# Projection and layernorm stage: layernorm scaling passes moved to ScalarE and GpSimd, input statistics issued one tile ahead

### Which function is being tuned?

```python
def _L0_attn_ref(x, ...):            # x is layernorm(input)
    ...                              # qkv, causal softmax attention with rpb bias -> o
    out = o @ proj_w.T + proj_b
    y = x + out
    return layernorm(y) * ln_g + ln_b
...
x = x + layernorm(_L0_attn_ref(layernorm(x), ...))
x = x + layernorm(_L0_ffn_ref(layernorm(x), w_gate, w_up, w_down))
```

### Which lines change?

The eviction of the transposes moves from VectorE to ScalarE. The scaling of each of the three layernorms moves from a VectorE subtract-and-multiply to a ScalarE activation with scale rs and bias -mean*rs, the bias made by one small VectorE operation. The multiply by g_bc and the add of b_bc move to GpSimd. The order per tile becomes: transposes and matmuls of tile qi, input statistics and scaling of tile qi+1, the rest of tile qi, load of x for tile qi+2; xn1 and its statistics get two buffers.

```diff
@@ -578,13 +578,17 @@
             wproj_bf = eB2(nc.sbuf_tensor("wproj_bf", [128, 8, D], BF16))
             o_fm = eB2(nc.sbuf_tensor("o_fm", [128, 8, 128], BF16))
             x_rld = eB2(nc.sbuf_tensor("x_rld", [128, 2, D], F32))
-            xn1 = eB2(nc.sbuf_tensor("xn1", [128, D], F32))
+            xn1 = eB2(nc.sbuf_tensor("xn1", [128, 2, D], F32))
             ybuf = eB2(nc.sbuf_tensor("ybuf", [128, D], F32))
             zbuf = eB2(nc.sbuf_tensor("zbuf", [128, D], F32))
             x1buf = eB2(nc.sbuf_tensor("x1buf", [128, 2, D], F32))
             st2 = eB2(nc.sbuf_tensor("st2", [128, 12], F32))
             mv2 = eB2(nc.sbuf_tensor("mv2", [128, 2], F32))
             rs2 = eB2(nc.sbuf_tensor("rs2", [128, 1], F32))
+            nb2 = eB2(nc.sbuf_tensor("nb2", [128, 1], F32))
+            mva = eB2(nc.sbuf_tensor("mva", [128, 2, 2], F32))
+            rsa = eB2(nc.sbuf_tensor("rsa", [128, 2], F32))
+            nba = eB2(nc.sbuf_tensor("nba", [128, 2], F32))
             g_bc = eB2(nc.sbuf_tensor("g_bc", [128, D], F32))
             b_bc = eB2(nc.sbuf_tensor("b_bc", [128, D], F32))
             pb_bc = eB2(nc.sbuf_tensor("pb_bc", [128, D], F32))
@@ -627,62 +631,96 @@
 
 
             tr2_ev = [0, 0]
-            pj_ev = [0, 0]
+            ypj = [0, 0]
             x1_st = [0, 0]
-            xr_used = [0, 0]
-            proj_mm = 0
-            for qi in range(NT):
+            x_free = [0, 0]
+            x_free_s = [0, 0]
+            s1_apply = [0, 0]
+            ytt = [0, 0]
+            zap = 0
+            x1ap = 0
+            ztt2 = 0
+            pm_box = [0]
+            d_x = [0, 0]
+
+            def b2_dma(qi):
                 par = qi % 2
-                P.wait("sync", vv, xr_used[par])
-                d_x = P.op("sync", lambda E, qi=qi, par=par: E.dma_start(
+                P.wait("sync", vv, x_free[par])
+                P.wait("sync", ss, x_free_s[par])
+                d_x[par] = P.op("sync", lambda E, qi=qi, par=par: E.dma_start(
                     out=x_rld[:, par, :], in_=x_in[qi * 128:(qi + 1) * 128, :]), sc_xr[par], 16)
+
+            def b2_s1(qi):
+                par = qi % 2
+                P.wait("vector", sc_xr[par], d_x[par])
+                if qi == 0:
+                    P.wait("vector", vv, bcd)
+                P.op("vector", lambda E, par=par: E.bn_stats(st2[:, 0:6], x_rld[:, par, 0:512]))
+                sb = P.op("vector", lambda E, par=par: E.bn_stats(st2[:, 6:12], x_rld[:, par, 512:1024]), vv)
+                P.wait("vector", vv, sb)
+                ag = P.op("vector", lambda E, par=par: E.bn_aggr(mva[:, par, :], st2[:]), vv)
+                P.wait("scalar", vv, ag)
+                lnx = P.op("scalar", lambda E, par=par: E.activation(
+                    rsa[:, par:par + 1], mva[:, par, 1:2], AF.Ln, bias=eps_sb[:], scale=1.0), ss)
+                P.wait("scalar", ss, lnx)
+                rr = P.op("scalar", lambda E, par=par: E.activation(
+                    rsa[:, par:par + 1], rsa[:, par:par + 1], AF.Exp, scale=-0.5), ss)
+                P.wait("vector", ss, rr)
+                nb = P.op("vector", lambda E, par=par: E.scalar_tensor_tensor(
+                    nba[:, par:par + 1], mva[:, par, 0:1], -1.0, rsa[:, par:par + 1],
+                    OP.mult, OP.mult), vv)
+                P.wait("scalar", vv, nb)
+                P.wait("scalar", vv, ytt[par])
+                s1_apply[par] = P.op("scalar", lambda E, par=par: E.activation(
+                    xn1[:, par, :], x_rld[:, par, :], AF.Identity,
+                    bias=nba[:, par:par + 1], scale=rsa[:, par:par + 1]), ss)
+                x_free_s[par] = s1_apply[par]
+
+            def b2_pe(qi):
                 P.wait("tensor", ss, b_end_ss)
                 for cg in range(2):
                     tpp = cg % 2
-                    P.wait("tensor", vv, tr2_ev[tpp])
-                    P.wait("vector", tt, proj_mm)
+                    P.wait("tensor", ss, tr2_ev[tpp])
+                    P.wait("scalar", tt, pm_box[0])
                     for c4 in range(4):
                         c = cg * 4 + c4
                         tp = P.op("tensor", lambda E, qi=qi, c=c, c4=c4, tpp=tpp: E.transpose(
                             ps_tr2[tpp][:, c4 * 128:(c4 + 1) * 128],
                             o_sb[:, qi, c * 128:(c + 1) * 128], id_bf[:]), tt)
-                    P.wait("vector", tt, tp)
-                    tr2_ev[tpp] = P.op("vector", lambda E, cg=cg, tpp=tpp: E.tensor_copy(
+                    P.wait("scalar", tt, tp)
+                    tr2_ev[tpp] = P.op("scalar", lambda E, cg=cg, tpp=tpp: E.activation(
                         o_fm[:].rearrange("p a b -> p (a b)")[:, cg * 512:(cg + 1) * 512],
-                        ps_tr2[tpp][:]), vv)
+                        ps_tr2[tpp][:], AF.Identity, scale=1.0), ss)
                 P.wait("tensor", gc_wp, d_wp)
-                P.wait("tensor", vv, max(tr2_ev))
+                P.wait("tensor", ss, max(tr2_ev))
+                mm = 0
                 for fh in range(2):
-                    P.wait("tensor", vv, pj_ev[fh])
+                    P.wait("tensor", vv, ypj[fh])
                     for kc in range(8):
                         mm = P.op("tensor", lambda E, fh=fh, kc=kc: E.matmul(
                             ps_pj[fh][:], o_fm[:, kc, :],
                             wproj_bf[:, kc, fh * 512:(fh + 1) * 512],
                             start=(kc == 0), stop=(kc == 7)), tt)
-                proj_mm = mm
-                P.wait("vector", sc_xr[par], d_x)
-                P.wait("vector", vv, bcd)
-                P.op("vector", lambda E, par=par: E.bn_stats(st2[:, 0:6], x_rld[:, par, 0:512]))
-                sb = P.op("vector", lambda E, par=par: E.bn_stats(st2[:, 6:12], x_rld[:, par, 512:1024]), vv)
-                P.wait("vector", vv, sb)
-                ag = P.op("vector", lambda E: E.bn_aggr(mv2[:], st2[:]), vv)
-                P.wait("scalar", vv, ag)
-                lnx = P.op("scalar", lambda E: E.activation(rs2[:], mv2[:, 1:2], AF.Ln, bias=eps_sb[:], scale=1.0), ss)
-                P.wait("scalar", ss, lnx)
-                rr = P.op("scalar", lambda E: E.activation(rs2[:], rs2[:], AF.Exp, scale=-0.5), ss)
-                P.wait("vector", ss, rr)
-                xn1d = P.op("vector", lambda E, par=par: E.tensor_scalar(
-                    xn1[:], x_rld[:, par, :], mv2[:, 0:1], rs2[:], OP.subtract, OP.mult), vv)
+                pm_box[0] = mm
+                return mm
+
+            def b2_s2(qi, mm):
+                nonlocal_ = {}
+                par = qi % 2
                 P.wait("vector", tt, mm)
+                P.wait("vector", ss, zap)
+                P.wait("vector", ss, s1_apply[par])
                 for fh in range(2):
-                    yb = P.op("vector", lambda E, fh=fh: E.scalar_tensor_tensor(
+                    st_ = P.op("vector", lambda E, fh=fh: E.scalar_tensor_tensor(
                         ybuf[:, fh * 512:(fh + 1) * 512], ps_pj[fh][:], 0.0,
                         pb_bc[:, fh * 512:(fh + 1) * 512], OP.add, OP.add), vv)
-                    P.wait("vector", vv, yb)
-                    pj_ev[fh] = P.op("vector", lambda E, fh=fh: E.tensor_tensor(
+                    P.wait("vector", vv, st_)
+                    yt = P.op("vector", lambda E, fh=fh, par=par: E.tensor_tensor(
                         ybuf[:, fh * 512:(fh + 1) * 512], ybuf[:, fh * 512:(fh + 1) * 512],
-                        xn1[:, fh * 512:(fh + 1) * 512], OP.add), vv)
-                P.wait("vector", vv, pj_ev[1])
+                        xn1[:, par, fh * 512:(fh + 1) * 512], OP.add), vv)
+                    ypj[fh] = yt
+                ytt[par] = yt
+                P.wait("vector", vv, yt)
                 P.op("vector", lambda E: E.bn_stats(st2[:, 0:6], ybuf[:, 0:512]))
                 sb = P.op("vector", lambda E: E.bn_stats(st2[:, 6:12], ybuf[:, 512:1024]), vv)
                 P.wait("vector", vv, sb)
@@ -692,13 +730,17 @@
                 P.wait("scalar", ss, lnx)
                 rr = P.op("scalar", lambda E: E.activation(rs2[:], rs2[:], AF.Exp, scale=-0.5), ss)
                 P.wait("vector", ss, rr)
-                zb = P.op("vector", lambda E: E.tensor_scalar(
-                    zbuf[:], ybuf[:], mv2[:, 0:1], rs2[:], OP.subtract, OP.mult), vv)
-                P.wait("vector", vv, zb)
-                zb = P.op("vector", lambda E: E.tensor_tensor(zbuf[:], zbuf[:], g_bc[:], OP.mult), vv)
-                P.wait("vector", vv, zb)
-                zb = P.op("vector", lambda E: E.tensor_tensor(zbuf[:], zbuf[:], b_bc[:], OP.add), vv)
-                P.wait("vector", vv, zb)
+                nb = P.op("vector", lambda E: E.scalar_tensor_tensor(
+                    nb2[:], mv2[:, 0:1], -1.0, rs2[:], OP.mult, OP.mult), vv)
+                P.wait("scalar", vv, nb)
+                P.wait("scalar", gg, ztt2)
+                zap_ = P.op("scalar", lambda E: E.activation(
```

(36 more changed lines are left out.)

### Where does the old version spend its time?

One profiled execution on the slowest core, in us unless ns is written; L12 is line 12 of the kernel. 1 busy time (PEld: TensorE's weight loads), 2 busy tenths in 40 slices (PEclk: granted clock), 3 DMA queues, 4 the chain that ended last, 5 costly groups with the idle time before them and its releaser, 6 DMA issues.

```text
span 2841.9 us, 28169 instructions; the slowest of 8 cores (2817.8 to 2841.9 us)
## 1 busy us (share of the span) xinstructions
PE 1763.3 (62%) x8702; PEld 685.2 (24%) x8702; DVE 1486.8 (52%) x2057; ACT 1039.3 (37%) x1331; POOL 74.4 (3%) x89
## 2 busy tenths in 40 slices
PE   2788587877887777423320003899899655555555
PEld 0333122222222222111100001344344222222222
DVE  5102466666666666566665555445544244444443
ACT  0230355555555554000002333333333154444443
POOL 0010000000000000000000000001000000000000
PEclk9999777777777787566665556999999876777767
DMA  4240332232322321211113121444543322222220
GB/s 113 38 47 13 79 85 76 71 83 61 85 69 61 85 68 38 67 45 55 49 45 111 44 96 43 149 168 165 198 168 115 123 82 89 89 89 89 89 89 30
DMA packets 83095, 238.44 MB, mean 84 GB/s; under 512 B 23427, under 2 KB 23555, under 8 KB 80902
## 3 DMA queue, kind: packets, MB, share of 16 engines
q1 hardware_dynamic: 48550, 167.88, 16.9%
q0 software_dynamic: 34400, 68.75, 10.2%
HBM read 204.70 MB, written 50.33 MB: 90 GB/s over the span
## 4 chain that ended last, share of the span: by engine, by line
PE 36%; DVE 28%; ACT 19%; issue 8%; DMA 8%; DVEq 1%; ACTq 0%; SPq 0%; POOLq 0%
PE ps_ws L388 7%; PE ps_g L938 6%; PE ps_st L499 6%; PE ps_u L942 5%; PE ps_qk L281 4%; ACT p_raw L506 3%; PE ps_o L534 3%; DVE p_sb L517 3%; DVE d_bfb L1034 3%; DVE xqgu_tm L1046 2%; DVE mpt L1014 2%; DMA x_rld<-x 2%; PE ps_v L312 2%; ACT xq_i32b L1029 2%; ACT d_bfb L1039 2%
## 5 line engine op out<-in xcount | busy, mean ns | idle before, releaser
L517 DVE TENSOR_TENSOR p_sb<-p_raw,e_sb 128x512 bf16<-128x512 f32 x640 | 404.3, 685 | 290.8 <-ACT p_raw L506 149.4
L506 ACT ACTIVATE p_raw<-ps_st,negmh 128x1024 f32<-128x1024 f32 x320 | 348.5, 1122 | 252.8 <-PE ps_o L534 149.3
L388 PE MATMUL ps_ws<-wabs,onec_f 128*1 128x512 f32 x384 | 274.8, 857 | 50.9 <-DVE wabs L376 46.6
L499 PE MATMUL ps_st<-q_sb,k_sb 64*128 64x512 bf16 x640 | 234.5, 454 | 98.4 <-ACT p_raw L506 92.2
L938 PE MATMUL ps_g<-wgq_sb,xq_fm 128*128 128x512 bf16 x1024 | 249.0, 387 | 44.4 <-DVE prod_sb L952 44.4
L1075 PE MATMUL ps_d<-wdq_sb,xqgu_fm 128*128 128x512 bf16 x1024 | 257.8, 419 | 14.9 <-ACT rs L1096 13.2
L942 PE MATMUL ps_u<-wuq_sb,xq_fm 128*128 128x512 bf16 x1024 | 242.6, 380 | 0.0
L658 PE MATMUL ps_pj<-wproj_bf,o_fm 128*128 128x512 bf16 x256 | 94.5, 549 | 233.7 <-DVE o_fm L650 229.9
L1060 PE MATMUL ps_t<-id_bf,xqgu_tm 128*128 128x128 bf16 x512 | 67.3, 301 | 243.1 <-DVE xqgu_tm L1046 225.2
L948 ACT ACTIVATE g_act<-ps_g,rsg 128x512 bf16<-128x512 f32 x128 | 87.8, 686 | 298.2 <-PE ps_u L942 292.4
L952 DVE TENSOR_TENSOR prod_sb<-g_act,ps_u 128x512 f32<-128x512 bf16 x128 | 86.9, 685 | 181.1 <-ACT g_act L948 169.9
(11 more groups left out here) (141 smaller groups left out, 1882.1 us busy)
## 6 DMA issues: line engine op xcount, KB each, us to landing
gu_scratch<-prod_sb SPq DMA_DIRECT2D x128, 256.0 KB, 2.4
gu_t<-gu_scratch SPq DMA_DIRECT2D x16, 2048.0 KB, 8.5
wchunk<-wgT SPq DMA_DIRECT2D x32, 512.0 KB, 4.5
wchunk<-wuT SPq DMA_DIRECT2D x32, 512.0 KB, 4.3
wchunk<-wdT SPq DMA_DIRECT2D x32, 512.0 KB, 4.0
x1t<-x_scratch SPq DMA_DIRECT2D x32, 512.0 KB, 7.9
wgf<-wgT POOLq DMA_DIRECT2D x16, 1024.0 KB, 7.5
wuf<-wuT POOLq DMA_DIRECT2D x16, 1024.0 KB, 9.0
```

Source lines behind the costliest of these rows:

```text
L388: mm = P.op("tensor", lambda E, f=f, u=u, upar=upar: E.matmul(ps_ws[:], onec_f32[:], wabs[:, upar, f * 512:(f + 1) * 512], start=(u % 32 = ...
L499: hh=hh, hc=hc: E.matmul(ps_st[m2][:, bi * 512:(bi + 1) * 512], k_sb[hh:hh + 64, hc, kc * 128:(kc + 1) * 128], q_sb[hh:hh + 64, hc, qd * 5 ...
L506: st_free[m2] = P.op("scalar", lambda E, m2=m2, m3=m3: E.activation(p_raw[:, m3, :], ps_st[m2][:], AF.Exp, bias=negmh[:], scale=1.0), ss)
L517: m3=m3: E.tensor_tensor(p_sb[:, m3, bi * 512:(bi + 1) * 512], p_raw[:, m3, bi * 512:(bi + 1) * 512], e_sb[:, par, off:off + 512], OP.mult ...
```

### How long did it take before?

| | |
|---|---|
| median of 3 runs | 2840.76 us (2835.62 to 2848.03) |
| the profiled execution's own time | 2843.39 us |
| its span on the slowest core (core 3) | 2841.9 us |
| spans of the cores | 2817.8 to 2841.9 us |
| busy: PE / DVE / ACT / POOL | 1763.3 / 1486.8 / 1039.3 / 74.4 us |
| projection stage, 1149 to 1500 us: PE / DVE / ACT / POOL busy | 101.2 / 221.4 / 23.9 / 0.0 us |

### What did the forecast say?

The prediction took one serial chain per projection tile, with an exposed load of x, as the bound. Terms of -0.5 + 0.6 + 0.5 + 2.5 = +3.1 us a tile, 50 us over 16 tiles, gave 2891 us, range 2866 to 2916.

### What happened to the run time?

Change in run time: +2.2%.

The changed kernel took 2898.94 us (median of 10 runs, 2894.55 to 2928.91), the kernel before 2841.03 us beside it: ratio 1.0216, 95% interval 1.0188 to 1.0244, slower by 53 to 69 us. It lies inside the range that was predicted.

What follows compares the result with a forecast made beforehand.

Steps and rivals of the forecast that it cites:

- The bound: Projection stage: each tile is one serial chain with a fresh 4.3 us wait for x; no engine sets the pace.
- GpSimd: Multiply and add by g_bc and b_bc per tile: 2.4 us each against VectorE's 1.23, +2.5 us with hand-overs.
- The scalings: Scaling zbuf and x1buf on ScalarE lengthens each tile's chain: +0.6 us for zbuf, +0.5 us for x1buf.
- The input path: From x1buf's scaling to the first read of ps_pj: load stays exposed, 8.8 us against 9.3, gaining about 0.5 us.
- TensorE's share: Behind x1buf's scaling: two ScalarE evictions (0.6 us each) and 7.0 us of matmuls give 8.5 us.
- The sum: Projection stage: -0.5 + 0.6 + 0.5 + 2.5 = +3.1 us a tile, 50 us over 16 tiles.
- The way to the other side: GpSimd no slower than VectorE's 1.23 us an operation, leaving 0.6 us a tile, about 2850 us; faster 0.04, same 0.07.

### Why was the prediction right?

The main cause of the measured +58 us (2841.0 to 2898.9, ratio 1.0216): passes of a layernorm that sit on one serial chain per tile were moved to engines that take longer for them, +3.73 us a tile with the hand-overs, and VectorE, which has the next step of that chain, has nothing else in its order meanwhile (6.4 us of waiting for GpSimd in every tile). With the multiply and add by g_bc and b_bc put back on VectorE alone the kernel took 2862.7 us; with the scalings of zbuf and x1buf put back alone 2873.5; with both put back 2837.1, 0.3% under the kernel before (ratio 0.9971).

- **The bound.** The prediction held that a tile is one chain over VectorE and a load, and that VectorE's busy share (221 of 351 us in the stage) does not set the pace. Right: VectorE lost 80 us of work and the kernel got slower. With the same operations in an order that puts the next tile's evictions, matmuls and input statistics inside VectorE's wait for GpSimd, a tile fell from 24.85 to 17.21 us and the kernel to 2787.4 us; that order takes the load and the matmuls off the chain too.
- **GpSimd.** Foretold +2.5 us a tile from an estimate of 2.4 us an operation; the trace shows 2.34 us an operation against 1.23 on VectorE, a ratio of 1.91, and +2.27 us a tile. Putting them back gave 2.15. By the Trainium skill ("GPSIMD Engine Reference", "Performance versus the Vector engine") a two-input add of 2048 columns is 1.96 times slower there; the trace agrees with its 1.91 at 1024 columns.
- **The scalings.** Foretold +0.6 for zbuf and +0.5 for x1buf, measured +0.72 and +0.74 in the timeline, 1.44 together when put back. Both were too small: a pass had been taken at 1.15 us and takes 1.24, and the rest is in the small bias operation and the hand-overs.
- **The input path.** Foretold: the load stays exposed, because the statistics of the very tile that is being loaded come next, and 0.5 us is won. VectorE waited 5.0 us a tile for it (70.2 / 14), 4.3 before, and what is left of the change once both groups of passes are back on VectorE gains 0.67 us a tile (21.67 to 21.00). The terms written for this path add up to 8.7 us and not to the 8.8 that were given.
- **TensorE's share.** Foretold 8.5 us from the scaling of x1buf to the end of the matmuls, with 7.0 for the matmuls (the written terms make 8.2, the rest being hand-overs that were not named). The 7.0 was too long: 6.05 us in the changed kernel, and 5.83 in the timeline before the change. It had been read up to VectorE's first use of ps_pj, which at that moment waited for xn1 and not for TensorE. It did not touch the sum, since the load path was the longer, but with a third buffer for x a tile fell by 1.0 us where 0.5 was expected.
- **The sum.** Foretold 3.1 us a tile, measured 3.18. That it is so close is in part luck: the scalings were taken 0.36 us too small together and GpSimd 0.23 too large. Counting 16 equal tiles missed the first one: 40.6 us from the first load to its residual add against 34.1, 6.5 more and not 3.1. ScalarE evicts its transposes only behind the statistics and the scaling of its x, where VectorE had evicted them ahead of the statistics, so the first matmul starts 5.0 to 5.4 us behind the first statistics and not 1.0 to 3.3. With 15 x 3.18 the stage grew by 54 us. The gap to 58 is inside the interval (53 to 69 us).
- **The way to the other side** (GpSimd no slower than VectorE, about 2850 us) did not happen. With the two operations back on VectorE, which is the same case, the kernel took 2862.7 us and not 2850: a tile took 1.03 us more than before the change where 0.6 were foretold, and the first tile 4.5 us more.

Not settled: the two groups of passes put back together gave 3.85 us a tile, singly 3.59. No run separates where the 0.26 comes from; the wait for the load differed between these kernels (73.5 us in 14 waits with the multiply and add put back, 71.4 with both groups), which explains part of it at most. Also open is what the offload costs or gains in the order with the next tile's work in the wait: no run has that order with the passes on VectorE, and an estimate from the rows (17.21 us less 3.73 for the passes plus 2.63 for the input statistics) puts such a tile at about 16.1 us, below the 17.21 with the offload.

### What carries over to other kernels?

Before moving work off the busiest engine, look at what that engine does next in its own order: if it is the consumer of the moved result, the move pays the slower engine's duration and two hand-overs, and the freed time is idle. Look at the order first: here the offload cost 58 us in one order, while in another the offload and the order together gained 54, of which the offload's own part is not shown and by the estimate above is a loss. Give the waiting engine the next tile's work, and try that order without the offload too. When two paths to one point are nearly equal (a load that is waited for 5 us, and the evictions and matmuls behind it), removing either alone gives only the difference; and a duration read up to a consumer's start is only the producer's if the consumer waited for it.

### What did the hardware show that was not expected?

- A small VectorE operation can wait for GpSimd. In the order with the next tile's work beside GpSimd, the 128x1 bias operation with two tensor inputs (mva and rsa) took 0.95 us in the median instead of 0.16: it starts at 1310.52 and ends at 1311.47, as GpSimd's multiply (1309.11 + 2.34 = 1311.45) does. Its input rsa had been ready since 1310.42. By the Trainium skill ("SBUF — State Buffer", "SBUF: two separate sides") a VectorE operation with two SBUF inputs and a GpSimd operation that reads SBUF exclude each other for the whole instruction; the trace agrees, at a size of 128x1. No operation of VectorE with one input starts beside GpSimd in that tile, so whether such a one would have waited is not shown. It cost nothing on the chain here.
- A 128x1024 pass of ScalarE over f32 takes 1.147 us with the bias as a per-partition tensor, 1.147 with the scale as one (that pass writes int32), and 1.240 us with both, as in the moved scalings. By the Trainium skill ("ScalarE: Activation LUTs", "What ACT_TABLE_LOAD costs") each such operand adds about 93 ns; the trace agrees for the second one, and no pass here has neither.
